# Unread products on TensorE behind the first gate product of each pair of chunks, layers 1 to 3

### Which function is being tuned?

```python
def _mingru(x, Wz, bz, Wh, bh):
    z = jax.nn.sigmoid(jnp.einsum('bsi,hi->bsh', x, Wz) + bz)
    h_tilde = jnp.tanh(jnp.einsum('bsi,hi->bsh', x, Wh) + bh)
    a = jnp.clip(1.0 - z, CLAMP_LO, CLAMP_HI)
    return _linear_scan(a, z * h_tilde)

def _stack(x, Wz, bz, Wh, bh, gamma, beta):
    h = x
    for i in range(L):
        h_new = _mingru(h, Wz[i], bz[i], Wh[i], bh[i])
        if i > 0:
            h_new = h_new + h
        h = _layernorm(h_new, gamma, beta)
    return h
```

### What was edited?

In every window of layers 1 to 3, behind the gate product of the even chunk, TensorE waits until the affine of the last chunk in `cols_bank` has read it. Then it multiplies the identity by itself into the last 128 columns of that bank, two times for even j and six times for odd j. Nothing reads these products; the next `to_cols` overwrites them. Each is a product of 128 by 128 by 128 in float32. Layer 0 and all that follows the layers keep their instructions.

```diff
+            def unread(n, dst):
+
+                for _ in range(n):
+                    pe.matmul(dst[:, 3 * P:4 * P], ident[:, :], ident[:, :], start=True, stop=True)
+
...
             def window(l, j, first=0, last=PAIRS, layer0=False):
 
                 gate_in(l, 2 * j, layer0)
+                if not layer0:
+                    pe.wait_ge(s["h_ready"], l * STEPS + 2 * j - 6)
+                    unread(6 if j % 2 else 2, cols_bank)
                 if layer0 and j < NG - 1:
                     turn_x(j + 1)
                 if first <= j - 1 < last:
                     to_rows(l, 2 * j - 2)
```

### Where does the old version spend its time?

The page is one execution under the profiler, slowest core; times in us unless marked ns, Lnnn a source line. Parts: engine busy times, 40 slices in busy tenths (PEclk is TensorE's granted clock), DMA queues, the critical chain, the costliest instruction groups (busy, mean ns, idle before and its releaser), DMA issues.

```text
span 321.3 us, 7278 instructions
## 1 busy us (share of the span) xinstructions
PE 247.2 (77%) x2319; PEld 166.8 (52%) x2319; DVE 239.9 (75%) x648; ACT 191.0 (59%) x416; POOL 169.1 (53%) x357
## 2 busy tenths in 40 slices
PE   1674588759687674797799998899899979589950
PEld 1352255436455363364465555456465858489850
DVE  5998697987988897476447497859888878738780
ACT  3385879996996986454756764656556433234410
POOL 2628555665655674712294158557143355745674
PEclk9999859998997998559999999999999997979995
DMA  4799960000000000000000000010025254546600
GB/s 142 200 332 336 336 178 2 0 1 2 0 0 2 2 1 0 2 0 0 2 2 4 2 2 3 17 52 2 2 81 155 75 157 130 160 106 200 173 25 22
DMA packets 22012, 23.37 MB, mean 73 GB/s; under 512 B 1842, under 2 KB 18639, under 8 KB 21975
## 3 DMA queue, kind: packets, MB, share of 16 engines
q1 hardware_dynamic: 20598, 19.72, 21.5%
q0 software_dynamic: 1376, 3.18, 2.8%
HBM read 10.80 MB, written 12.29 MB: 72 GB/s over the span
## 4 chain that ended last, share of the span: by engine, by line
PE 34%; DVE 30%; POOL 15%; issue 10%; ACT 4%; DMA 3%; DVEq 2%; POOLq 1%; SPq 0%; ACTq 0%
PE scores L853 7%; PE bank L902 6%; POOL ln_tmp L490 5%; DVE pair_st L1357 4%; PE bank L707 3%; DVE mneg L1472 3%; DVE early L1351 3%; PE scores L749 2%; PE scores L736 2%; PE scores L869 2%; DVE h_fwd L1640 2%; DVE early L1369 2%; DVE sums L1480 1%; DVE h_bwd L1649 1%; DVE h_bwd L1648 1%
## 5 line engine op out<-in xcount | busy, mean ns | idle before, releaser
L1472 DVE TENSOR_REDUCE mneg<-scores 128x8 bf16<-128x1024 f32 x32 | 38.9, 1220 | 27.9 <-PE scores L853 27.9
L1196 ACT ACTIVATE probs<-scores 128x1024 f32<-128x1024 f32 x32 | 33.0, 1031 | 29.7 <-PE scores L873 29.6
L1351 DVE TENSOR_TENSOR_SCAN early<-a_both,bank 128x512 f32<-128x512 f32 x32 | 38.6, 1210 | 1.9 <-issue 1.4
L465 POOL TENSOR_SCALAR a_both<-early 128x508 f32<-128x508 f32 x32 | 19.6, 612 | 30.3 <-ACT early L1081 26.9
L707 PE MATMUL bank<-ident,early 128*128 128x128 f32 x136 | 24.0, 306 | 5.7 <-ACT h_bwd L1098 2.2
L622 POOL DMA_INDIRECT sorted_rows<-pay,place x16 | 16.2, 1013 | 21.5 <-DVE place L1530 18.0
L749 PE MATMUL scores<-ident,early 128*128 128x128 f32 x64 | 16.4, 322 | 14.2 <-DVE early L1369 14.2
L490 POOL TENSOR_TENSOR ln_tmp<-ln_tmp,minus_half 128x8 f32<-128x8 f32 x16 | 26.4, 1649 | 1.2
L1091 ACT ACTIVATE early<-bank,pair_co 128x128 f32<-128x128 f32 x64 | 24.5, 489 | 2.2 <-POOLq L498 2.2
L1339 DVE SCALAR_TENSOR_TENSOR bank<-early,scores 128x512 f32<-128x512 f32 x28 | 19.3, 689 | 7.9 <-ACT scores L1083 7.0
L1081 ACT ACTIVATE early<-scores,gate_wT 128x512 f32<-128x512 f32 x28 | 19.9, 711 | 8.2 <-PE scores L736 3.2
(11 more groups left out here) (251 smaller groups left out, 697.3 us busy)
## 6 DMA issues: line engine op xcount, KB each, us to landing
sorted_rows<-blank SPq DMA_DIRECT2D x1, 8710.0 KB, 31.9
w_of<-in_L_ffn_W_dram SPq DMA_DIRECT2D x19, 256.0 KB, 2.7
late<-sorted_rows SPq DMA_DIRECT2D x15, 130.0 KB, 2.5
x_rows<-in_x_dram SPq DMA_DIRECT2D x4, 256.0 KB, 3.2
w_s<-in_L_ffn_W_dram SPq DMA_DIRECT2D x4, 256.0 KB, 4.2
x_rows<-sorted_rows SPq DMA_DIRECT2D x4, 130.0 KB, 2.9
ctx_rows<-in_ctx_dram SPq DMA_DIRECT2D x1, 256.0 KB, 3.3
ctx_rows<-in_L_ffn_b_dram SPq DMA_DIRECT2D x1, 256.0 KB, 31.8
```

Source lines behind the costliest of these rows:

```text
L465: pool.tensor_scalar(a_buf[d][:, (k // 2) % 2, :, keep], tiles(keep_buf[:, i, :])[:, :, keep], CLAMP_HI, CLAMP_LO, ALU.min, ALU.max).then_ ...
L1196: act.activation(probs[:, n % 2, :, :].rearrange("p (i h j) q -> p h i j q", i=2, j=4)[:, h], exp_banks, ACT.Exp, scale=SCALE).then_inc(s[ ...
L1351: dve.tensor_tensor_scan(out_s, a, b, 0.0, ALU.mult, ALU.add).then_inc(s["s_ready"], 1)
L1472: dve.tensor_reduce(mneg[:, n % 2, h::2, 0:4], high_banks if max_at(n, h) else low_banks, AX.X, ALU.max, negate=True).then_inc(s["mx_r"], 1)
```

### What were the times without the change?

| what | value |
|---|---|
| median of three runs | 323.79 us |
| the profiled execution: its own time, its span | 323.0 us, 321.3 us |
| TensorE matmul busy in the span | 247.2 us (77%), 2319 instructions |
| VectorE busy | 239.9 us (75%) |
| ScalarE busy | 191.0 us (59%) |
| GpSimd busy | 169.1 us (53%) |
| mean granted clock of TensorE | 0.926 |
| chain that ended last: TensorE, VectorE, GpSimd, issue | 34%, 30%, 15%, 10% |

### What was expected?

In layers 1 to 3 it saw no always-full engine but a chain of waits round VectorE, GpSimd's coefficients and TensorE. 323.8 less 5.5 saved plus 1.5 for even windows gave 319.8 us, range 316.5 to 323.5.

### What happened to the run time?

New time over old: 0.9922, so faster.

The changed kernel takes 320.16 us (median of 20 executions, 317.45 to 323.46), the kernel before 322.29 us (20 executions, 320.3 to 325.87). The ratio is 0.9922 with a 95% interval of 0.9899 to 0.9944: 2.5 us faster, between 1.8 and 3.3. The ratio leaves out the slow executions of either kernel, so it is not the ratio of the two medians, which are 2.1 us apart. The profiled execution of the changed kernel took 320.49 us, its span is 318.8 us.

The account below looks back on a forecast made before the run.

Parts of the forecast that it names:

- main step: Layers 1 to 3: filler products keep TensorE busy enough that its clock does not fall, saving 5.5 us in sum.
- That the clock would not fall, and that the six products are free: Odd windows: six products, about 1.5 us, lie inside the 2.02 us gap, cost nothing and hold the clock.
- That layer 1 is a case like layers 2 and 3: Slow stretches in layers 1 to 3, clock 0.53, 0.58 and 0.52, would all run at the full clock.
- layer 1's slow stretch: Layer 1: TensorE holds the chain for 4.4 us at clock 0.53; 2.3 us at full clock, 2.1 saved.
- The saving of 5.5 us: Layers 1 to 3: three stretches at full clock save 2.1, 1.7 and 1.7 us, all on the chain.
- The charge of 1.5 us for even windows: Six even windows: a quarter of the delay charged, 1.5 us in all, as VectorE and ScalarE have other work.
- The delay: Even windows: with the two products TensorE's turn to rows starts about 1.0 us later.
- The rest of the kernel: Attention behind the layers keeps its work, but its slow stretches may move by a few us either way.

Follow-up runs that it names:

- third trace of the changed kernel: The changed kernel run once more with no edit against it, one execution of 320.28 us.
- second trace of the kernel before: The kernel before, run again with no edit, ten executions; ratio to itself 1.0047 (1.0006 to 1.0088).

### Why was the prediction right in its main step, and where its terms were off?

The main cause of the measured gain is that TensorE keeps the full clock in the odd windows of layers 1 to 3 (the second and the fourth of each layer). The kernel before lost it there behind gaps of about 2 us, in which TensorE waited for VectorE's norm; six products fill 1.60 us of such a gap. In four traces without these six products the clock fell nine times behind such a gap, at a cost of 1.34 to 1.37 us each; in four traces with them it never did. From the first scan of layer 1 to the last scan, the layers take 76.2 to 78.0 us without them and 73.5 to 74.3 with them. With all products taken out and only the earlier wait kept, the clock fell twice, the layers took 76.2 us and the time was that of the kernel before (ratio 1.0023, 0.9985 to 1.0061); with the two products of even windows alone the layers took 76.2 us as well. So in these traces the six products do it, not the wait and not the two. Beyond the traced executions the mean granted clock of the span points the same way: 0.942 over twenty executions of the changed kernel against 0.928 over 31 of the kernel before, and 0.940 over four against 0.924 over seven where both ran in one session.

The Trainium skill (TensorE: Matmul & The Clock Gate, section "What's actually happening") says that the default state is the throttled one and that activity releases it; the traces agree, since the stretches at 0.52 to 0.66 appear behind idle time of TensorE, and those in odd windows go away when it works through it.

Point by point:

- **That the clock would not fall, and that the six products are free: held in odd windows.** The clock in the first trace of the changed kernel was 1.00 from the first scan of layer 1 to the last, and the scans on both sides of six products are 2.71 us apart, 2.72 before. One exception: the third trace of the changed kernel has a fall at the head of layer 1, behind a gap of 2.19 us that the change does not fill; it cost 0.78 us.
- **That layer 1 is a case like layers 2 and 3: not so.** The largest of the three savings, 2.1 us, was put on layer 1's slow stretch. In that trace the clock had been at 0.50 since about 41.3 us, nearly 3 us before that stretch, behind a gap of 3.06 us in the first window of layer 1, which the six products do not fill. A second trace of the kernel before has this fall too, and it cost 0.2 us. With the wait the gap is 2.68 us, with the wait and the two products about 2.2, and behind it the clock fell in one of six such traces; whether the change helps there is open. It makes about 0.3 of the 3.3 us that the layers gain in the mean.
- **The saving of 5.5 us: too large.** It came from shrinking each whole low stretch by its clock: 2.1, 1.7 and 1.7 us. The scans show 1.69, 1.34 and 1.36 us, 4.4 in sum. At the full clock TensorE is no longer what the next step waits for: where the chain of the kernel before goes through its turn and its gate product (0.85 and 1.71 us), that of the changed kernel goes through VectorE's scan (1.12 us). And one trace was taken to stand for every execution: which odd windows lose the clock differs from one to another, with two or three such falls in each of the four traces without the six products. In the mean the layers gain 3.3 us.
- **The charge of 1.5 us for even windows: not there.** The delay was foreseen and came (0.92 us later), but the scan interval across such a window stayed at 3.69 us against 3.70. So the whole delay fits into slack, and the layers took 76.20 us with these two products alone and 76.22 with none.
- **The rest of the kernel: put into the range, not into the sum.** It is 0.7 us longer in the mean of four traces each. In the first trace of the changed kernel, where it was largest, the experts ran at a mean granted clock of 0.85, where the kernel before and the two other traces of the changed kernel have 0.90, and one load of sorted rows there holds the chain for 4.38 us, while the profile's page gives 2.3 us as the median of such loads. The load alone is not the difference: one of 4.01 us is on the chain of the third trace too, whose experts took 71.0 us. Whether the 0.7 us are chance or come with the change, these eight traces do not settle.
- **The time:** 320.16 us lies close to the 319.8 that was forecast, but in part by luck, because two misses meet. The forecast took 323.79 us for the kernel before, the median of three executions; over twenty it is 322.29. The gain was forecast at 4.0 us and is 2.5.

The chain of the changed kernel for the load of 4.38 us (start, length, what):

```profile
286.95 4.38 DMA late<-sorted_rows
291.33 0.04 issue
291.37 0.34 PE bank L707
```

TensorE's turn of those rows waits 1.17 us for it, and the clock is at 0.50 behind it, from about 293 to 296 us.

### What carries over to other kernels?

Where a granted clock near 0.5 follows a wait of TensorE, on the chain that sets the end, filler products inside that wait can pay: here 1.60 us of unread work in a gap of 2 us saved 1.36 us a fall. Put them into the gaps that precede the falls, no longer than the wait leaves free; the two products elsewhere gave nothing that the layers show. Whether other work of TensorE, such as turns, would hold the clock as well was not tried. Read the saving from an interval of the engine behind (scan to scan), not from the low stretch alone, and from more than one trace, since the falls move.

### What did the runs show of the hardware that was not expected?

The falls are not tied to a place in the program. In one trace of the kernel before they came in the second window of layers 2 and 3, in another in the second of 2 and 3 and the fourth of 3, and in the kernels with the wait alone or with the two products of even windows alone in the fourth of 2 and 3. Each came behind a gap of 1.97 to 2.38 us, while four other gaps of 1.97 to 2.37 us in the same windows of the latter two kernels passed at full clock. The Trainium skill (TensorE: Matmul & The Clock Gate, section "What's actually happening") says that the chip's look at the activity runs freely and does not start anew with a kernel; the moving falls agree with that.

The time of one and the same kernel scatters, and its granted clock with it: the kernel before ran between 320.3 and 325.87 us in twenty executions, and ten further ones of it compared at 1.0047 (1.0006 to 1.0088) with 31 others. Of these 41, the 13 with a mean granted clock up to 0.922 took 323.7 us in the mean, the 23 at 0.930 or more 322.0.
